# Condition matrices fetched by SyncE with register addresses instead of indirect gathers

### What is the reference?

```python
w = weights[conditions]                      # 32 of 200 matrices of 64x64, f32
h = jnp.einsum('bct,bcd->bdt', x, w)         # x: 32 x 64 x 512
gate = jnp.einsum('th,nh->tn', xt, Wg)       # xt: h as 2048 x 512; Wg, Wu: 4096 x 512
up = jnp.einsum('th,nh->tn', xt, Wu)         # Wg, Wu, Wd from 4-bit codes times scales
gelu = jnp.tanh(0.7978845608028654 * (gate + 0.044715 * gate ** 3)) * gate * 0.5 + gate * 0.5
out = jnp.einsum('tn,hn->th', gelu * up, Wd) # Wd: 512 x 4096
return x + out.reshape(B, S, H)
```

### What was edited?

The index vector is fetched and clamped on one partition. SyncE waits for it and for the cleared diagonal, then reads each sample's index into a register and issues one transfer of 64 rows of 256 bytes for it, straight into the diagonal block: 8 after the first x load, 24 after the second, and then the other loads as before. Gathers, row numbers, the copies and `mix` are gone; TensorE waits for the transfers of its pair.

```diff
         @block.sync
         def _(sp):
-            sp.dma_start(who[:, :], itok.rearrange("(o b) -> o b", o=1).to_broadcast([P, B])
-                         ).then_inc(who_loaded, 16)
+            sp.dma_start(who[:, :], itok.rearrange("(o b) -> o b", o=1)).then_inc(who_loaded, 16)
...
+            def place_mix(b):
+                tile, half = b // (P // C), b % (P // C)
+                sample = sp.value_load(held[0:1, b:b + 1], min_val=0, max_val=SAMPLES - 1)
+                sp.dma_start(mix_pair[half * C:(half + 1) * C, tile, half, :],
+                             cond_w[bass.ds(sample, 1)].rearrange("o c d -> (o c) d")
+                             ).then_inc(mix_loaded[tile // 2], 16)
+
             load_x(0)
+            sp.wait_ge(who_held, 1)
+            sp.wait_ge(mix_cleared, 1)
+            for b in range(B // 4):
+                place_mix(b)
             load_x(1)
+            for b in range(B // 4, B):
+                place_mix(b)
             load_x(2)
             load(0, 0, GATE)
             load_x(3)
...
         @block.gpsimd
-            for b in range(P // C):
-                nc.gpsimd.iota(chan[b * C:(b + 1) * C, :], [[0, TT]], base=0,
-                               channel_multiplier=1).then_inc(chan_made, 1)
-            pool.wait_ge(chan_made, P // C)
...
-            def gather(t):
-                pool.indirect_dma_start(
-                    out=mix[:, t, :], out_offset=None,
-                    in_=cond_w.rearrange("s c d -> (s c) d"),
-                    in_offset=bass.IndirectOffsetOnAxis(ap=row[:, t:t + 1], axis=0)
-                ).then_inc(mix_loaded[t // 2], 16)
...
-            pool.wait_ge(row_made, P // C)
-            for t in range(TT):
-                gather(t)
...
         @block.vector
-            dve.wait_ge(who_held, 1)
-            dve.wait_ge(chan_made, P // C)
-            for b in range(P // C):
-                half = slice(b * C, (b + 1) * C)
-                nc.vector.scalar_tensor_tensor(row[half, :], held[half, :].rearrange("p (t b) -> p b t", b=P // C)[:, b],
-                                               float(C), chan[half, :], ALU.mult, ALU.add).then_inc(row_made, 1)
...
-            def place_mix(pair):
-                dve.wait_ge(mix_loaded[pair], 16 * 2)
-                for b in range(P // C):
-                    part = (slice(b * C, (b + 1) * C), slice(pair * 2, pair * 2 + 2))
-                    nc.vector.tensor_copy(mix_pair[part + (b,)], mix[part]).then_inc(mix_placed, 1)
...
             for pair in range(TT // 2):
-                pe.wait_ge(mix_placed, (pair + 1) * (P // C))
+                pe.wait_ge(mix_loaded[pair], 16 * 4)
```

More of the change, by code:

```diff
@@ L124, in build @@
         w_product = sb("w_product", [P, 1], F32)
-        mix = sb("mix", [P, TT, D], F32)
         mix_pair = sb("mix_pair", [P, TT, P // C, D], F32)
[L128 to L131, removed]
+        who = sb("who", [1, B], I32)
+        held = sb("held", [1, B], I32)
         bank = ctx.enter_context(nc.psum_tensor("bank", [P, 8, N], F32))
@@ L142, in build @@
         who_loaded = sem("who_loaded")
-        chan_made = sem("chan_made")
         who_held = sem("who_held")
-        row_made = sem("row_made")
         scales_loaded = sem("scales_loaded")
@@ L168, in build @@
         mix_cleared = sem("mix_cleared")
-        mix_placed = sem("mix_placed")
         mix_loaded = [sem(f"mix_loaded{pair}") for pair in range(TT // 2)]
@@ L580, in _ @@
                                     ALU.mult).then_inc(w_diagonal_done, 1)
-            dve.wait_ge(mix_cleared, 1)
-            place_mix(0)
             dve.wait_ge(w_top_done, 1)
@@ L590, in _ @@
             scale(*FIRST[0])
-            place_mix(1)
             turn(*FIRST[0], 0)
-            place_mix(2)
             whole_piece(FIRST[1])
             for pair in range(3, TT // 2):
-                place_mix(pair)
                 if pair == 6:
```

### Where does the old version spend its time?

The page is one execution under the profiler, slowest core; times in us unless marked ns, Lnnn a source line. Parts: engine busy times, 40 slices in busy tenths (PEclk is TensorE's granted clock), DMA queues, the critical chain, the costliest instruction groups (busy, mean ns, idle before and its releaser), DMA issues.

```text
span 1057.4 us, 16072 instructions
## 1 busy us (share of the span) xinstructions
PE 1022.2 (97%) x4744; PEld 470.4 (44%) x4744; DVE 843.1 (80%) x1519; ACT 361.5 (34%) x567; POOL 144.4 (14%) x133
## 2 busy tenths in 40 slices
PE   4787999999999999999999999999999999999998
PEld 4433444444444444444444444444444444444443
DVE  5988888887878788787888887878888787887655
ACT  5564333333333332333333233333323323333221
POOL 5333101111100110101011010011101001101000
PEclk9899999999999999999999999999999999999999
DMA  8320201002020100202011020200102020000012
GB/s 233 40 33 1 33 0 25 8 3 31 0 32 0 23 9 0 32 0 32 0 20 12 0 32 0 32 0 16 16 0 32 0 32 0 0 1 0 1 60 100
DMA packets 142804, 23.36 MB, mean 22 GB/s; under 512 B 138048, under 2 KB 138048, under 8 KB 142784
## 3 DMA queue, kind: packets, MB, share of 16 engines
q1 hardware_dynamic: 141840, 21.80, 11.9%
q10 hardware_dynamic: 432, 0.79, 0.2%
q0 software_dynamic: 512, 0.53, 0.2%
HBM read 18.89 MB, written 4.19 MB: 22 GB/s over the span
## 4 chain that ended last, share of the span: by engine, by line
PE 90%; DVE 6%; ACT 1%; DMA 1%; POOL 1%; issue 1%; DVEq 0%
PE bank L749 30%; PE bank L751 30%; PE bank L750 30%; POOL mix L323 1%; PE bank L734 1%; DVE w_row L522 1%; DVE codes L510 1%; DMA who<-itok_B 1%; DVE inter_lo L653 1%; DMA mix<-L_cond_weights,row 1%; DVE shifted L502 0%; DVE w_col L533 0%; DVE tanh L641 0%; DVE inter L647 0%; DVE scale_now L514 0%
## 5 line engine op out<-in xcount | busy, mean ns | idle before, releaser
L749 PE MATMUL bank<-h_hi,w_hi 128*128 (+1 forms) x1024 | 389.5, 380 | 4.6 <-DVE h_lo L563 2.2
L751 PE MATMUL bank<-h_hi,w_lo 128*128 (+1 forms) x1024 | 389.5, 380 | 0.0
L750 PE MATMUL bank<-h_lo,w_hi 128*128 (+1 forms) x1024 | 389.5, 380 | 0.0
L331 POOL TENSOR_TENSOR w_lo<-w_col,w_hi 128x512 f32 (+1 forms) x96 | 111.6, 1163 | 802.7 <-ACT w_hi L401 802.6
L749 PE MATMUL bank<-w_hi,inter_hi 128*128 128x512 f16 (+1 forms) x512 | 194.7, 380 | 7.7 <-DVE inter_lo L653 7.7
L751 PE MATMUL bank<-w_down_small,inter_lo 128*128 128x512 f16 (+1 forms) x512 | 194.8, 381 | 0.0
L750 PE MATMUL bank<-w_lo,inter_hi 128*128 128x512 f16 (+1 forms) x512 | 194.8, 380 | 0.0
L660 DVE SCALAR_TENSOR_TENSOR acc<-bank,down_unit,acc 128x512 f32 (+1 forms) x256 | 178.8, 740 | 1.9 <-PE bank L751 1.9
L449 ACT ACTIVATE poly<-bank,gate_unit 128x512 f32<-128x512 f32 x128 | 87.8, 686 | 229.4 <-PE bank L751 227.1
L641 DVE SCALAR_TENSOR_TENSOR tanh<-tanh,bank 128x512 f32<-128x512 f32 x128 | 88.1, 688 | 96.6 <-ACT tanh L458 96.6
L749 PEld LDWEIGHTS bank<-h_hi,w_hi 128*128 128x128 f16 x1024 | 100.4, 98 | 128.7 <-POOL h_lo L339 4.9
(11 more groups left out here) (53 smaller groups left out, 482.1 us busy)
## 6 DMA issues: line engine op xcount, KB each, us to landing
acc<-x SPq DMA_DIRECT2D x8, 512.0 KB, 5.4
packed<-L_ffn_gate_W_packed SPq DMA_DIRECT2D x64, 64.0 KB, 1.9
packed<-L_ffn_up_W_packed SPq DMA_DIRECT2D x64, 64.0 KB, 2.0
packed<-L_ffn_down_W_packed SPq DMA_DIRECT2D x64, 64.0 KB, 2.2
out<-acc SPq DMA_DIRECT2D x16, 256.0 KB, 2.0
scales<-L_ffn_gate_scales SPq DMA_DIRECT2D x64, 4.0 KB, 2.0
scales<-L_ffn_up_scales SPq DMA_DIRECT2D x64, 4.0 KB, 2.0
scales<-L_ffn_down_scales SPq DMA_DIRECT2D x64, 4.0 KB, 2.2
```

The lines of the kernel that those rows point to most:

```text
L331: nc.gpsimd.tensor_tensor(weight_piece(w_lo, slot, kind, half), in_blocks(w_col[:, kind, :]), weight_piece(w_hi, slot, kind, half), ALU.su ...
L749: nc.tensor.matmul(ps, a_hi, b_hi, start=(n == 0), stop=False)
L750: nc.tensor.matmul(ps, a_hi, b_lo, start=False, stop=False)
L751: last = nc.tensor.matmul(ps, a_lo, b_hi_for_lo, start=False, stop=(n == len(terms) - 1))
```

### How fast was the old version?

| | before |
|---|---|
| median of 3 runs | 1058.4 us |
| the profiled execution, its span | 1057.4 us |
| TensorE matmul busy | 1022.2 us (97%) |
| VectorE busy | 843.1 us (80%) |
| ScalarE / GpSimd busy | 361.5 / 144.4 us |
| mean granted TensorE clock | 0.991 |
| mean DMA rate, 0 to 15 / 15 to 30 us | 220 / 213 GB/s |
| a fetch of 64 KB of up weights, issue to landing (median) | 2.0 us |

### What happened to the run time?

New time over old: 1.0295, so slower.

| | before | after |
|---|---|---|
| median of the runs beside each other | 1059.03 us (4 runs) | 1090.63 us (4 runs, 1090.37 to 1091.36) |
| ratio, 95% interval | | 1.0295 [1.0281, 1.031]: slower |
| the profiled execution, its span | 1057.4 us | 1089.0 us |
| TensorE / VectorE / GpSimd busy | 1022.2 / 843.1 / 144.4 us | 1026.6 / 837.5 / 128.7 us |
| largest hidden value read (`h_most`) | 38.50 us | 70.09 us |

The change made the kernel 31.6 us slower, and all of it arises ahead of one instruction. `h_most` moved from 38.50 to 70.09 us, which is 31.59 us; the span grew by 31.6 us.

What follows compares the result with a forecast made beforehand. TensorE was taken to bound the steady part, with the start set in the prologue: placements to 38.5 us and the work behind them put the largest value at 62.4 us, 24 us later, hence 1082 us, range 1065 to 1103 us.

Steps and rivals of the forecast that it cites:

- Only a shift of the start counts: Whole kernel: TensorE bounds the steady part, 97% busy, so the end moves by as much as the prologue's start.
- SyncE's queue, not GpSimd's, sets when data come: Prologue: 32 register loads and 32 transfers on SyncE stand ahead of the third x load and all weight loads.
- The gathers and copies leave the path: Prologue: 16 gather issues on GpSimd, 1.27 us apart (7.3 to 26.4 us), and VectorE's copies are removed from the path.
- the sum: Prologue: placements from 3.5 us to 38.5 us, then issues, landing, weight piece and reductions; largest value read at 62.4 us.
- The pace of a placement, 1.1 us: SyncE's queue in the prologue: estimated time per register load and transfer, bounds 0.5 and 1.75 us; 35 us in all.
- The faster kernel that I gave 0.04: Rival: register loads hide behind the queue, x and diagonal come sooner than 31 us, kernel ends at 1054 us; chance 0.04.
- The free-load bound of 0.5 us: SyncE's queue: lowest pace of a placement if the register load is free, from a fixed-address fetch (12.48 to 12.99).
- the bound sum: Prologue: the same sum at a pace of 0.5 us per placement, giving +5 us.
- The 23.9 us between the placements and the largest value: Prologue, behind the placements: issues 8.5 us, landing 2.0, VectorE's second weight piece 2.7, eight reductions with unpack and mask 10.7.

### Why was the prediction right, and where its sizes were off?

The main cause of the 31.6 us: 32 register loads and transfers stand one after another in SyncE's queue, at about 1.25 us each, ahead of the third x load and all weight loads, and hold them back until 43.9 us. With the same 32 register loads and transfers issued from GpSimd, and SyncE's loads in their old order, the kernel took 1068.75 us: 20 of the 31.6 us were gone though every transfer was still made. With only this work added to the kernel before, whose gathers kept feeding TensorE, the kernel took 1095.78 us, 38.4 us more than without it: the whole loss was there.

- **Only a shift of the start counts.** Held. From the reduction that reads the largest hidden value to the end of the span it is 1018.9 us before and after, and 1018.9 to 1020.0 us in every kernel measured. What the prologue loses is not given back.
- **SyncE's queue, not GpSimd's, sets when data come.** Held, by the two runs above. In the kernel after TensorE waited 26.59 us for the third x pair and VectorE 39.33 us for the first weights, while the mean DMA rate between 30 and 45 us was 14 GB/s.
- **The gathers and copies leave the path, and this gains nothing against the new queue.** Held in the sum, which had no term for them. They had been on the path: in the kernel before the chain to the largest value runs over the gathers, the landing of one at 26.76 us and a copy. So the start had been waiting for them, and the third x load, issued about 41 us later, cost 31.6 us and not 41; no run takes the gathers away without putting the placements in, so this split is read from the traces alone. With the placements in SyncE's queue it made next to no difference whether the gathers and copies were there too: the kernel that kept them and had the placements added read its largest value 4.1 us later than the changed kernel, and 3.35 us of that came from the later index.
- **The pace of a placement, 1.1 us (between bounds of 0.5 and 1.75 us).** Mis-sized. From the first register load at 3.1 us to the third x load at 43.93 us it was 40.8 us, of which 0.6 us are the second x load, which the sum left out; that leaves 1.26 us for each placement. I had 35 us for the 32 of them, from 3.5 us on. That is 5.8 us too short, less 0.4 us of the start. The register load itself is 0.264 us, the check and the address arithmetic on the value another 0.21 us, a move 0.03 us and the issue 0.469 us; the gaps between these small instructions add 0.28 us. The faster kernel that I gave 0.04, in which the register loads hide behind the queue, fell with this: they stand in it.
- **The free-load bound of 0.5 us.** Mis-sized. With constant addresses and no register load the same transfers went out every 0.63 us and the kernel took 1070.02 us; the bound sum had given +5 us, and 12.6 us were measured. I had taken the price from an issue of weights. The different shape does not explain the gap by itself, since the same 64-row transfers took 0.469 us behind register work and 0.597 us without it. By this run 19.0 of the 31.6 us go with the register part of a placement and 12.6 us with the 32 issues.
- **The 23.9 us between the placements and the largest value** (issues of weights and x, landing, one weight piece, eight reductions). 26.2 us measured. The issues took 9.3 us and not 8.5, since two x loads are among them; the landing took 1.4 us and not 2.0. The last stretch, with the reductions, took 12.9 us and not 10.7: twice VectorE waited for ScalarE's copy of the hidden values (0.93 and 0.73 us), and a mask took 1.39 us where its median is 0.42. The sum had only the path over the weights. At these two waits another was the later one, over the x loads: the fifth x load is issued at 53.25 us, behind the weights, ScalarE waits 2.50 us for it and turns it at 57.20 us, and the copies that VectorE waits for stand behind this turning and the next.

The errors add up: 5.8 - 0.4 + 2.3 = 7.7 us, the distance between the 62.4 us that I forecast for the largest value and the 70.09 measured. The start and the landing came sooner than forecast; what outweighed them was the pace, a guess between two far bounds, and the waits that lie between the durations.

The order of the queue mattered little in the one other order that was run. With 28 placements moved behind the weight and x loads the kernel took 1086.88 us: 26.2 us of work behind the last placement became 7.1 us, but the queue still had to issue everything, and TensorE waited 28.4 us for matrices.

The Trainium skill, "DMA: Bandwidth & Descriptors", section "Issuing engines are not separate DMA queues", says that issuing on several engines at once "will only save the time on the sequencer it takes to initiate the DMA, which is usually small relative to the DMA itself". By that rule moving the placements to GpSimd saves sequencer time alone. The runs agree, and show that this time need not be small: with about 1.25 us per placement on the sequencer against a median of 1.9 us from issue to landing, 32 of them in one queue cost 31.6 us, and issuing them from GpSimd gave 20 of these back.

### What carries over to other kernels?

Before moving transfers to another engine's queue, list what already stands in that queue behind them, and charge each moved transfer its whole pace there, with the gaps between the sequencer's small instructions: here 0.63 us with a fixed address and about 1.25 us with one from a register. Compare that sum with the time at which the next load in the queue is first needed, and not with the busy time of the engine it came from. From it goes the time for which the start was waiting for something else anyway, here the gathers: about 41 us of delay cost 31.6 us. If the prologue feeds a compute-bound loop, look for one instruction through which all of the start passes; here the one that reads the largest value told the span of all six kernels to about 1 us.

### What did the runs show of the hardware that I had not expected?

- A register load from SBUF (`TENSOR_LOAD` in the trace) took 0.264 us on SyncE (median of 32). The Trainium skill, "DMA: Bandwidth & Descriptors", section "Latency and other measured facts", gives a floor of about 600 ns for `tensor_load`; the measurement here is less than half of that and decides. Even the whole group of load, arithmetic, check and move, 0.50 us by its medians without the gaps, is below the figure.
- An issue got dearer when nothing stood ahead of it: the plain transfers with fixed addresses had a median of 0.597 us each back to back, while the same transfers behind register work had 0.469 us. So taking out the register work and its gaps, 0.78 us of a placement's 1.25, made it only 0.62 us shorter. No run here tells why.
- In the kernel after, 16 matmuls of one x pair took 3.75 to 3.78 us for each of the first four pairs and 2.0 us for each of the last four (5.92 us for three pairs, 2.02 us for the last), although the granted clock was 1.00 in all these stretches. TensorE had been idle for 3.71, 26.59 and 1.37 us ahead of the second, third and fourth; but idle time just ahead does not sort them, as the last pair came after 1.36 us of it. The record of the clock alone does not show this difference; the durations do. No run here separates what it comes from. It can stand on the path: in the kernel with 28 placements moved back, the last pair's 16 matmuls took 3.38 us after 3.21 us of waiting, and ScalarE's copy waited for them.
- A VectorE mask of 128x512 took 1.39 us instead of 0.42 while GpSimd ran a 1.16 us subtraction beside it (62.84 to 64.00 us). The same pair of instructions met in the kernel with fixed addresses, and the mask took 1.39 us there too. The Trainium skill, "SBUF — State Buffer", section "Who interferes with whom", says that the two engines share a pair of ports under an exclusive lock. The overlap in these traces agrees with it; it was not tested by itself.
